# Order of one queue in the third layer of a four-layer graph network, and of the work at its three borders

**Trace summary.** The page is one execution under the profiler, slowest core; times in us unless marked ns, Lnnn a source line. Parts: engine busy times, 40 slices in busy tenths (PEclk is TensorE's granted clock), DMA queues, the critical chain, the costliest instruction groups (busy, mean ns, idle before and its releaser), DMA issues.

```text
span 1769.5 us, 22899 instructions
## 1 busy us (share of the span) xinstructions
PE 1434.3 (81%) x6078; PEld 919.2 (52%) x6078; DVE 1420.3 (80%) x3056; ACT 1111.9 (63%) x2769; POOL 1235.5 (70%) x910
## 2 busy tenths in 40 slices
PE   4788888888888487777758788788789699999995
PEld 2555555555555376666645444444445355555552
DVE  5898998999898599999977676775777577788874
ACT  1677887888787768888884555455556434443342
POOL 7888888777778787778755554544544558888874
PEclk8888888888888799999988988888889899999998
DMA  7444444534443556777652433434324433344320
GB/s 167 97 101 106 107 113 112 110 98 108 97 110 77 130 144 183 184 185 191 181 142 73 142 96 109 132 97 127 108 86 129 128 83 93 95 101 102 92 78 22
DMA packets 165797, 205.06 MB, mean 116 GB/s; under 512 B 66825, under 2 KB 97920, under 8 KB 165668
## 3 DMA queue, kind: packets, MB, share of 16 engines
q1 hardware_dynamic: 108068, 179.45, 36.5%
q0 software_dynamic: 57600, 24.15, 8.2%
HBM read 147.12 MB, written 70.80 MB: 123 GB/s over the span
## 4 chain that ended last, share of the span: by engine, by line
PE 44%; DVE 20%; ACT 18%; issue 7%; DMA 6%; POOL 4%; SPq 1%; POOLq 0%; DVEq 0%; ACTq 0%
PE po L1368 20%; PE pb L1603 7%; DMA rel<-in_etype 5%; DVE bst L754 5%; PE pt L1357 4%; ACT x L1066 4%; DVE run L829 3%; POOL slot_all L532 3%; PE pc L1477 2%; ACT so L1262 2%; ACT res L1066 2%; PE po L1363 2%; ACT do L1066 2%; ACT xt L1109 2%; ACT so L1066 2%
## 5 line engine op out<-in xcount | busy, mean ns | idle before, releaser
L532 POOL DMA_INDIRECT xs<-target_rows,slot_all x236 | 315.0, 1335 | 234.4 <-DMA xs<-source_rows 157.9
L1066 ACT ACTIVATE x<-y,nmr,rst 125x128 f32<-125x128 f32 x800 | 322.6, 484 | 100.3 <-DVE nmr L779 100.3
L1368 PE MATMUL po<-wnt,rt 128*125 128x384 f32 x800 | 299.5, 521 | 0.0
L1357 PE MATMUL pt<-ident,x 125*128 125x125 f32 x800 | 130.7, 289 | 112.4 <-issue 112.4
L1368 PEld LDWEIGHTS po<-wnt,rt 128*125 128x125 f32 x800 | 163.3, 207 | 98.2 <-issue 23.4
L964 DVE SCALAR_TENSOR_TENSOR masked<-rel,st 128x500 f32<-128x500 int32 x175 | 107.0, 671 | 121.3 <-DMA rel<-in_etype 104.1
L1368 PE MATMUL po<-wnt,run 128*125 128x384 f32 x600 | 201.5, 486 | 0.0
L539 POOL DMA_INDIRECT out_rows<-do,last_all x100 | 146.6, 1466 | 65.4 <-issue 44.7
L1357 PEld LDWEIGHTS pt<-ident,x 125*128 125x128 f32 x800 | 100.3, 153 | 149.4 <-issue 147.9
L1603 PE MATMUL pb<-masked,wr 128*128 128x500 f32 x350 | 167.7, 623 | 0.0
L1066 ACT ACTIVATE do<-yd,nmr,rst 125x128 f32<-125x128 f32 x400 | 163.7, 483 | 6.2 <-DVE nmr L779 6.2
(11 more groups left out here) (190 smaller groups left out, 3100.8 us busy)
## 6 DMA issues: line engine op xcount, KB each, us to landing
xin<-in_x SPq DMA_DIRECT2D x100, 224.0 KB
out_rows<-res SPq DMA_DIRECT2D x100, 224.0 KB
source_rows<-so SPq DMA_DIRECT2D x75, 224.0 KB
target_rows<-do SPq DMA_DIRECT2D x75, 224.0 KB
xs<-source_rows SPq DMA_DIRECT2D x59, 224.0 KB
same<-same_d SPq DMA_DIRECT2D x50, 250.0 KB, 4.6
rel<-in_etype SPq DMA_DIRECT2D x50, 250.0 KB, 4.8
xd<-target_rows SPq DMA_DIRECT2D x46, 224.0 KB
```

The lines of the kernel that those rows point to most:

```text
L532: return nc.gpsimd.indirect_dma_start(out=to, out_offset=None, in_=table, in_offset=bass.IndirectOffsetOnAxis(ap=index, axis=0), bounds_ch ...
L1066: last = A(to[:, j, :], y[:, j, :], ACT.Identity, scale=rst[s][:, k:k + 1], bias=nmr[s][:, k:k + 1])
L1357: last = nc.tensor.transpose(tile_of(to, j), rows_[:, j, :], ident[0:R, 0:R])
L1368: last = mm(po[0:R, j * 512:j * 512 + NT * D], left(j), wnt[:, k, :, :].rearrange("k t d -> k (t d)"), start=start, stop=stop, skip_group_ ...
```

**Starting point.**

- time, median of 3 runs: 1772.02 us (1771.62 to 1773.1)
- the profiled execution's own time: 1771.28 us
- its span: 1769.5 us
- busy: PE, DVE, ACT, POOL: 1434.3, 1420.3, 1111.9, 1235.5 us
- third layer, start of one chunk's scan to the next (L829, at 1109.82 and 1127.83): 18.0 us
- second layer (700 to 800): busy DVE, POOL in 100 us: 96.6, 79.1 us
- third layer (1080 to 1200): busy PE, DVE in 120 us: 97.6, 79.7 us
- fourth layer (1500 to 1600): busy PE, DVE in 100 us: 100.0, 78.7 us
- granted TensorE clock: second, third, fourth layer in these stretches: 1.00, 0.87, 1.00

**Computes.**

```
x = layernorm(x + attention(x, src, dst, edge_attr, edge_weight))        # first layer
x = layernorm(x + relu(([x, mean of x[src] by dst] @ W1 + b1) @ W2 + b2))  # second
x = layernorm(x + segment_sum((x[src] @ weight[edge_type_8]), dst))        # third, 8 relations
x = layernorm(x + updated(x, src, dst, edge_type_3, node_type_3))          # fourth, 3 types
```

**Patch.** In the third layer's loop of the queue `sources2(c + 4)` moves behind `relations2`, `targets2` and `sums2`. At the borders the last chunk's target rows are normalized and stored ahead of its source rows, dense work that stood before the first edge work of the next layer is spread among it, and fewer slot gathers stand before the first border: they are spread at three a turn over the second layer, and type gathers fill what is left, the last behind the third layer. The core of the diff, without the like moves on the other engines:

```diff
-        SOONER = 13
+        SOONER = 10
...
             targets1(1)
-            store_sources0(EC - 1)
             store_targets0(EC - 2)
             store_targets0(EC - 1)
+            store_sources0(EC - 1)
...
                 if c == EC - 1:
                     sources2(0)
                     relations2(0)
+                    store_targets1(c - 1)
+                    store_targets1(c)
                     sources2(1)
                     relations2(1)
-                    sums2(0)
-                    targets2(0)
-                    sums2(1)
-                    sources2(2)
-                if c >= 1:
+                    store_sources1(c - 1)
+                elif c >= 1:
                     store_sources1(c - 1)
                     store_targets1(c - 1)
+                if c >= 1:
                     store_dense(d - 7)
-            store_targets1(EC - 1)
             store_sources1(EC - 1)
+            sums2(0)
+            targets2(0)
+            sources2(2)
+            sums2(1)
...
                 if d + 3 < NC:
                     load_dense(d + 3)
-                if there(c + 4):
-                    sources2(c + 4)
                 if there(c + 2):
                     relations2(c + 2)
                 if there(c + 1):
                     targets2(c + 1)
                 if there(c + 2):
                     sums2(c + 2)
+                if there(c + 4):
+                    sources2(c + 4)
                 if c == EC - 1:
                     sources3(0)
+                    sums3(0)
                     targets3(0)
-                    sums3(0)
-                    sources3(1)
-                    sums3(1)
-                    sources3(2)
                 if c >= 1:
                     store2(c - 1)
+                if c == EC - 1:
+                    store2(c)
+                    sources3(1)
+                    sources3(2)
+                    sums3(1)
...
                 if there(c + 3):
                     rows1(c + 3)
-                late = SOONER + 2 * (c // 3) + c % 3
-                if c % 3 < 2 and there(late):
-                    k, n = slot_ring(late)
-                    pool.wait_ge(s_slot[k], 16 * T * (n - 1))
-                    slots1(late * T, (late + 1) * T, s_slot[k])
-                elif c > EC // 2:
-                    types2(typed, typed + 2)
-                    typed += 2
+                for i in range(SOONER * T + 3 * c, min(SOONER * T + 3 * c + 3, EC * T)):
+                    k, n = slot_ring(i // T)
+                    if i % T == 0:
+                        pool.wait_ge(s_slot[k], 16 * T * (n - 1))
+                    slots1(i, i + 1, s_slot[k])
...
+            types2(typed, EC * T)
             landed(3)
...
             scales(TAIL, 3, s_tail)
             factors1(EC - 1, TAIL, 0, 1)
-            for d in range(block_of(1, EC - 1), block_of(1, EC) + GAP):
+            step(V.memset(run[:, 0, C:C + 1], 0.0))
+            for d in range(block_of(1, EC - 1), block_of(1, EC) + 1):
                 only_dense(d)
...
             masks(0, range(1, REL))
+            only_dense(block_of(1, EC) + 1)
             masks(1, range(1, 1 + EARLY))
...
-            for d in range(block_of(2, EC - 1), NC + 2 * LAG):
+            for d in range(block_of(2, EC - 1), NC + 2 * LAG - 1):
                 only_dense(d)
+            read(NC + 2 * LAG - 1)
...
             message_sums(0)
+            d = NC + 2 * LAG - 1
+            step(measure(d, chain_of(d) % 2, (2, 0, 1)))
+            variances(chain_of(d) % 2, 4, 1)
+            scales(chain_of(d) % 2, 4, s_ln)
...
+            dense_turns(2 * EC - 2)
+            dense_products(2 * EC - 2)
+            dense_turns(2 * EC - 1)
             pe.wait_ge(ph[0]["eN"], EC)
             pe.wait_ge(ph[0]["nF"], EC)
             turn_sources1(0)
             turn_targets1(0)
+            dense_products(2 * EC - 1)
...
             turns2(0)
-            relations2(0, range(REL))
+            relations2(0, range(REL // 2))
+            turn_rt(d - 1)
+            relations2(0, range(REL // 2, REL))
+            turn_xt(d - 1)
             turns2(1)
+            dense_products(d - 1)
```

More of the change, by code:

```diff
@@ L497, in _ @@
             targets3(1)
-            store2(EC - 1)
             for d in range(block_of(2, EC - 1) - 6, NC):
@@ L951, in _ @@
             variances(TAIL, 3, 1)
+            dve.wait_ge(s_w3, 64)
+            V.tensor_tensor(wr[:, 1:REL, :], wr[:, 1:REL, :], wr[:, 0:1, :].broadcast_to([D, REL - 1, D]), ALU.subtract)
             scales(TAIL, 3, s_tail)
             factors1(EC - 1, TAIL, 0, 1)
-            for d in range(block_of(1, EC - 1), block_of(1, EC) + GAP):
+            step(V.memset(run[:, 0, C:C + 1], 0.0))
+            for d in range(block_of(1, EC - 1), block_of(1, EC) + 1):
                 only_dense(d)
@@ L975, in target_rows2 @@
                 return stats(yd[b], s, g)
-            V.memset(run[:, 0, C:C + 1], 0.0)
-            dve.wait_ge(s_w3, 64)
-            step(V.tensor_tensor(wr[:, 1:REL, :], wr[:, 1:REL, :], wr[:, 0:1, :].broadcast_to([D, REL - 1, D]), ALU.subtract))
             masks(0, range(1, REL))
+            only_dense(block_of(1, EC) + 1)
             masks(1, range(1, 1 + EARLY))
@@ L1199, in _ @@
                 rows_of(2 * c + 1, s, (5, 1))
-                source_rows0(c, s)
-                if c >= 1:
-                    target_rows0(c - 1, s, 7)
                 if there(c + 1):
+                    source_rows0(c, s)
+                    if c >= 1:
+                        target_rows0(c - 1, s, 7)
                     evacuate_rt(2 * c + 1)
@@ L1214, in _ @@
                     evacuate_targets(c + 2, 0, 0, dt, ACT.Copy)
-            for d in range(2 * EC, 2 * EC + GAP):
-                only_dense(d)
+            only_dense(2 * EC)
+            evacuate_dense(2 * EC - 1)
             evacuate_sources(0, 1, 7, 1.0)
             evacuate_targets(0, 1, 7, dt, ACT.Copy, 1.0)
+            dense_chain(2 * EC + 1)
             evacuate_rt(block_of(1, 0) - 2)
@@ L1236, in _ @@
                     evacuate_targets(c + 2, 1, 7, dt, ACT.Copy, 1.0)
-                first_rows(d, k % 2, 3)
-                act.wait_ge(q["stS"][b], (c // 2) * ROWS)
-                normalize(so[b], ys[b], k % 2, 4).then_inc(q["nS"], 1)
                 if there(c + 2):
+                    first_rows(d, k % 2, 3)
+                    act.wait_ge(q["stS"][b], (c // 2) * ROWS)
+                    normalize(so[b], ys[b], k % 2, 4).then_inc(q["nS"], 1)
                     first_roots(chain_of(d + 1) % 2, 6)
@@ L1245, in _ @@
                 normalize(do[b], yd[b], k % 2, 5).then_inc(q["nD"], 1)
-                results_of(d, k % 2, 2)
+                if there(c + 2):
+                    results_of(d, k % 2, 2)
             b, q, d = (EC - 1) % 2, ph[1], block_of(1, EC - 1)
+            k = chain_of(d - 1)
             act.wait_ge(s_tail, 2)
@@ L1251, in _ @@
             normalize(do[b], yd[b], TAIL, 2).then_inc(q["nD"], 1)
+            first_rows(d - 1, k % 2, 3)
+            act.wait_ge(q["stS"][1 - b], ((EC - 2) // 2) * ROWS)
+            normalize(so[1 - b], ys[1 - b], k % 2, 4).then_inc(q["nS"], 1)
             act.wait_ge(q["stS"][b], ((EC - 1) // 2) * ROWS)
             normalize(so[b], ys[b], TAIL, 1).then_inc(q["nS"], 1)
+            results_of(d - 1, k % 2, 2)
             dense_chain(d)
-            for d in range(block_of(1, EC), block_of(1, EC) + GAP):
-                only_dense(d)
             def source_rows2(c):
@@ L1263, in source_rows2 @@
                 last.then_inc(q["nS"], 1)
+            d = block_of(1, EC)
+            evacuate_dense(d - 2)
             evacuate_sources(0, 2, 7)
@@ L1267, in _ @@
             source_rows2(0)
+            dense_chain(d)
+            evacuate_dense(d - 1)
             act.wait_ge(ph[2]["vM"], REL - 1)
             evacuate_sources(1, 2, 7)
+            dense_chain(d + 1)
             source_rows2(1)
@@ L1291, in _ @@
                 normalize(do[b], yd[b], k % 2, 3).then_inc(q["nD"], 1)
-                results_of(d, k % 2, 1)
-            b, q = (EC - 1) % 2, ph[2]
+                if there(c + 2):
+                    results_of(d, k % 2, 1)
+            b, q, d = (EC - 1) % 2, ph[2], block_of(2, EC - 1)
             first_roots(TAIL, 1)
@@ L1298, in _ @@
             normalize(do[b], yd[b], TAIL, 0).then_inc(q["nD"], 1)
-            dense_chain(block_of(2, EC - 1))
-            for d in range(block_of(2, EC), NC + 2 * LAG):
+            results_of(d - 1, chain_of(d - 1) % 2, 1)
+            dense_chain(d)
+            for d in range(block_of(2, EC), NC + 2 * LAG - 1):
                 only_dense(d)
+            evacuate_dense(NC + 2 * LAG - 3)
             def messages3(c):
@@ L1330, in _ @@
             targets3(0)
+            dense_chain(NC + 2 * LAG - 1)
             evacuate_sources(1, 3, 0)
@@ L1560, in target_products1 @@
                 product(pb, lambda j: tile_of(dt, j), wab[:, 0, :], start=True, stop=False)
```

(21 more changed lines are left out.)

**Effect.** Change in run time: -6.7%.

| | before | after |
|---|---|---|
| time, median | 1771.82 us (4 runs, 1768.39 to 1773.1) | 1651.96 us (4 runs, 1650.91 to 1654.2) |
| ratio | | 0.9328 (95% interval 0.9312 to 0.9344) |
| span of the profiled execution | 1769.5 us | 1650.4 us |
| second layer, first to last scan | 275.0 us | 274.5 us |
| third layer, first to last scan | 426.3 us | 312.9 us |

A forecast was written before the change was run, and what follows sets the result against it. The third layer's turns were taken as bound by the late relation broadcast, then by the chain from scan to scan. 1772 - 92 - 10 - 9 + 2 = 1663 us; it predicted 1662 us, between 1638 and 1692.

The forecast's parts named there:

- The main cause: Third layer: VectorE's idle time ends with the relation broadcast's landing, queued behind source rows that wait for ScalarE; 4.86 us idle.
- The turn, forecast at 14.0 us and 23 x 4.0 = 92 us: Third layer: steady turns fall from 18.0 to 14.0 us, 13.1 plus 1.3 us of early masks; 23 loads save 92 us.
- The chain that it named for the new turn: Third layer: the turn is set by scan, turn back, relation matmuls, ScalarE's rows, roots, factors, scan; 13.1 us between scans.
- When the load could go out: Third layer: the relation load's true condition, the masks of the chunk before, was met at 1114.0; it goes about 7 us sooner.
- the reserve: Third layer: the relation load lands near 1118.8, before VectorE comes free at about 1121.
- The first border, 10 us: Border before the second layer: twelve fewer slot gathers free 19 us, of which the landing of target rows leaves about 10.
- The second border, 4 us: Border between second and third layers: work put into its fillers saves 4 us.
- the second layer, 2 us lost: Second layer: three slot gathers a turn instead of 2.7 cost 2 us, as GpSimd is nearly full.
- The third border, 5 us gained: Border between third and fourth layers: work put into its fillers saves 5 us.
- 27 us of idle GpSimd: Behind the third layer: the 17 type gathers moved there take 27 us in which GpSimd is idle.
- The way to the other side, 1780 us,: Source rows late, third-layer turns still 18 us, moved type gathers delay the fourth layer 20 us: 1780 us; slower given 0.02.

**Why the prediction was right, and where its terms missed.**

The main cause, as forecast: in the third layer the load of the relation types stood in the queue behind the load of source rows, which waits for ScalarE, and VectorE idled 5.5 us a turn for its landing (104.1 us in 19 turns). With that one load moved ahead alone, the kernel took 1660.95 us against 1774.84 us before (ratio 0.9361, 0.9344 to 0.9377); with the whole change made but this order put back it took 1756.46 us. Part of what the load cost came by way of the clock, which the forecast did not name. The measured 1652 us lies within the stated range of 1638 to 1692 us, 10 us below the likeliest case of 1662 us. That it came so near is in part luck: the third layer gave 21 us more than forecast, the second layer 3 us more, and the borders, the fourth layer and the kernel's two ends together 14 us less. The terms, one by one:

- **The turn, forecast at 14.0 us and 23 x 4.0 = 92 us.** It was 13.1 us, and the layer gave 113.4 us. Three sizes were off, two of them one way and one the other. The prediction added 1.3 us for the early masks to a pair of turns that had none; but they run from 1088.67 to 1089.93 while VectorE would be waiting for ScalarE's roots, which end at 1089.87, so they cost nothing. And it took one turn of 18.0 us for all, where the mean of the steady turns was 18.6 us: one of the shorter ones was read. Against these, it counted 23 turns, where 19 waited for the load (104.1 us) and three others lost 9 us together. The chain that it named for the new turn, over TensorE's matmuls and ScalarE's rows to the roots, holds, with VectorE's own work at the same length beside it.
- **When the load could go out.** The prediction held that its condition, "the masks of the chunk before", was met at 1114.0. This step failed: the condition was misread. The buffer has two halves, so the load waits for the masks of two chunks before, which were done before the turn began. After the change it goes out at 1091.55, ahead of the masks that start at 1091.82, and only its place behind stores and the dense load decides when. This made the reserve larger than forecast, 10.2 us from issue to use, where in the kernel before 4.2 to 5.2 us passed from the issue to the mask that stood waiting for it; the conclusion stood.
- **The clock.** The prediction had no term for it. Before, TensorE stood idle for 3.6 us in the turn read ahead of the turn back, and the granted clock of the layer was 0.88, a mean over stretches at 1.2 GHz and at 2.4 GHz: the two matmuls of 500 columns behind the turn back took 1.88 us, against 1.01 us after the change. With the relation load moved ahead alone the clock was 1.00; with the whole change made but this order put back it was 0.87. With matmuls filling the idle stretch in the kernel before, it was 1.00 too, and VectorE still waited for the load, 4.5 us in the turn read: so the idle time pulled the clock down, and the load caused both. The Trainium skill, "TensorE: Matmul & The Clock Gate", section "HAM oscillation — how this bites in real kernels", describes this pattern, a wait for a DMA in each round that throws TensorE back to its lower clock; the trace agrees, 0.88 against 1.00, though TensorE waits here for the scan, and VectorE, which runs the scan, for the load. The lower clock sits inside the wait: it delays the source transposes, so ScalarE's rows, so the load. From the turn back to the source transposes TensorE took 6.4 us in the mean before, and 4.3 us after; the rest of a turn was as long in the run with the filled stretch as before, 10.8 and 10.9 us. By that about 2.2 of the 5.5 us of a turn are the clock's, some 40 of the layer's 113 us, and the other 3.3 us of a turn the load's place at a full clock: an estimate, as no run had the full clock, the late load and nothing else.
- **The first border, 10 us.** It gave 9.0 us, near the forecast: the first gather moved from 611.48 to 599.89. No run changed this border or the second one alone.
- **The second border, 4 us; the second layer, 2 us lost.** 5.0 us were gained, and nothing was lost: its turns stayed near 11.5 us. VectorE is 97% busy there (241.7 us of 250) and has no wait of note, while GpSimd is 78% busy, so three slot gathers a turn held nobody up.
- **The third border, 5 us gained.** This step failed. From the third layer's last scan to the fourth's first 2.1 us were gained, and the fourth layer then took 8.6 us longer. Two parts of the change work against it. The type gathers moved behind the third layer were said to fall into "27 us of idle GpSimd"; that idle time was of a layer with 18 us turns, where GpSimd stood idle for 32.2 us before the first gather of the next layer. With the old order put back the moved gathers ended 1.6 us before the last target rows had landed, and the border took 24.6 us. With 13 us turns they and the last four turns' own, 29 in a row, end 5 us after these rows could have been gathered, and it takes 31.7 us. With four a turn, so that none is left, it takes 24.7 us and the kernel took 1645.89 us. And the last dense block, put behind the fourth layer's first sums, stood on ScalarE ahead of the second chunk's sources while its roots waited for VectorE; with the changed kernel's block alone put back to its old place the kernel took 1644.43 us, the second scan came 5.4 us after the first and not 14.0 us, and the fourth layer took 322.7 us and not 331.3 us. The two put right together were not run.
- **The way to the other side, 1780 us,** had the source rows come late for the gathers, and the moved type gathers hold back the fourth layer by 20 us. The source rows went out 3.3 us after the source transposes, as before (1099.62 behind 1096.28), and VectorE and TensorE never waited for what came of them. The type gathers did hold the fourth layer back, by 5 us and not by 20.

**What to carry to other kernels.**

A queue that issues in program order makes every load wait for the conditions of those ahead of it: list for each load when its own condition is met, and put the one that the chain needs next in front of any that waits for an engine late in the turn. Where such a wait leaves TensorE idle, look at its granted clock too: part of the loss may come from there, and goes with the wait. When a change makes a layer's turns shorter, count anew what was hidden in their idle time, above all work moved there by the same change. Work deferred past a border must not stand on an in-order engine ahead of the next stage's second chunk.

**What the runs showed of the hardware.**

A direct load behind a waiting one in the same queue is not issued, though its own condition is met: with the old order put back into the changed kernel, the relation load went out at 1103.16, right behind the source rows at 1102.36, while the masks that it waits for had ended by 1076.3. The Trainium skill, "DMA: Bandwidth & Descriptors", section "Anatomy of one DMA — SWDGE (gpsimd) path", says that the DMA engines do not wait on semaphores and that any such wait is made by the issuing sequencer before dispatch; the SyncE queue's rows here behave so.

At a DMA share of 0.58 and 155 GB/s in place of 0.39 and 110 GB/s no load of the third layer came late for VectorE: the extra traffic of the faster turns cost nothing that can be seen.

Nine float32 matmuls of 384 columns show as 18 rows and take 5.97 us at the full clock, 0.66 us each; who fills an idle stretch has to count with that.
